# Taking gathered rows out of the matmuls of a graph network: maxima from the ring, products added on VectorE

**Profiler page.** How to read it: one execution, slowest core, us unless ns; L and a number is a source line. 1 busy time by engine, 2 the same in 40 slices (tenths; PEclk the granted TensorE clock), 3 DMA queues, 4 the chain that set the end, 5 groups by cost and what they waited for, 6 DMA issues and landing times.

```text
span 3254.9 us, 24361 instructions
## 1 busy us (share of the span) xinstructions
PE 2502.8 (77%) x6466; PEld 1198.2 (37%) x6466; DVE 1456.6 (45%) x3424; ACT 200.8 (6%) x447; POOL 2382.0 (73%) x2508
## 2 busy tenths in 40 slices
PE   8787666666665888787878788688888888888877
PEld 6532222222222533333333333363333333334335
DVE  2576555555555533333333333323333333333337
ACT  2100000000001500000000000010000000000005
POOL 7567777777776677777777777667777777777766
PEclk9888888888887999999999999899999999999999
DMA  8567666666665777777777777687777777777765
GB/s 285 188 225 240 224 226 223 221 221 214 211 212 175 245 241 245 247 243 242 241 241 242 241 246 245 200 282 240 256 246 248 252 247 255 247 251 247 247 210 153
DMA packets 261238, 762.04 MB, mean 234 GB/s; under 512 B 54675, under 2 KB 107774, under 8 KB 224622
## 3 DMA queue, kind: packets, MB, share of 16 engines
q0 software_dynamic: 120048, 327.78, 33.7%
q1 hardware_dynamic: 87678, 353.79, 28.4%
q10 hardware_dynamic: 53376, 78.93, 7.9%
HBM read 413.88 MB, written 346.40 MB: 234 GB/s over the span
## 4 chain that ended last, share of the span: by engine, by line
POOL 44%; DMA 19%; PE 17%; issue 16%; DVE 2%; ACT 2%; DVEq 0%; ACTq 0%; SPq 0%; POOLq 0%
POOL gath L590 43%; DMA gath<-table,src_sb 16%; PE edge_ps L869 5%; PE edge_ps L762 3%; PE edge_ps L846 3%; PE edge_ps L867 2%; PE side_ps L762 2%; POOL gath L617 1%; DVE hist L415 1%; ACT x_sb L702 1%; DMA gath<-runs,end_row 1%; PE edge_ps L770 1%; DMA table<-hist 1%; DVE hist L450 1%; ACT gath L702 1%
## 5 line engine op out<-in xcount | busy, mean ns | idle before, releaser
L590 POOL DMA_INDIRECT gath<-table,src_sb x2296 | 2172.8, 946 | 757.1 <-issue 651.6
L415 DVE SCALAR_TENSOR_TENSOR hist<-hist,lift,edge_ps 128x256 f32<-128x256 f32 x2346 | 1126.9, 480 | 1595.0 <-PE edge_ps L869 1162.4
L869 PE MATMUL edge_ps<-gath,ident 128*128 128x512 f32 x1564 | 848.4, 625 | 345.6 <-DMA gath<-table,src_sb 344.7
L867 PE MATMUL edge_ps<-w_e,he_sb 128*128 128x512 f32 x1564 | 817.3, 605 | 5.6 <-DMA he_sb<-in_he 5.1
L846 PE MATMUL edge_ps<-gath,ident 128*128 128x512 f32 x732 | 469.1, 765 | 282.4 <-DMA gath<-table,src_sb 247.7
L869 PEld LDWEIGHTS edge_ps<-gath,ident 128*128 128x128 f32 x1564 | 279.7, 193 | 826.2 <-DMA gath<-table,src_sb 597.9
L867 PEld LDWEIGHTS edge_ps<-w_e,he_sb 128*128 128x128 f32 x1564 | 296.5, 195 | 353.5 <-issue 336.8
L846 PEld LDWEIGHTS edge_ps<-gath,ident 128*128 128x128 f32 x732 | 151.9, 236 | 542.2 <-DVE hist L415 269.7
L660 ACT COPY hv_sb<-side_ps 128x256 f32<-128x256 f32 x147 | 54.8, 372 | 2790.2 <-PE side_ps L764 2790.2
L617 POOL DMA_INDIRECT gath<-runs,end_row x147 | 152.7, 1039 | 49.0 <-issue 43.3
L770 PE MATMUL edge_ps<-dst_f,onehot 128*128 128x512 f32 x200 | 78.0, 514 | 12.5 <-DVE onehot L338 12.5
(11 more groups left out here) (136 smaller groups left out, 1121.0 us busy)
## 6 DMA issues: line engine op xcount, KB each, us to landing
runs<-hist SPq DMA_DIRECT2D x285, 1024.0 KB, 5.2
he_sb<-in_he ACTq DMA_DIRECT2D x194, 256.0 KB, 3.1
gath<-table,src_sb POOLq DMA_INDIRECT x2296, 3.4
table<-hist SPq DMA_DIRECT2D x72, 256.0 KB, 3.6
back_T<-x1T ACTq DMA_DIRECT2D x98, 128.0 KB, 2.3
runs<-hist SPq DMA_DIRECT2D x33, 256.0 KB, 2.9
x_sb<-in_x SPq DMA_DIRECT2D x49, 128.0 KB, 4.7
back_T<-msgT ACTq DMA_DIRECT2D x49, 128.0 KB, 2.7
```

Source lines behind the costliest of these rows:

```text
L415: state = V.scalar_tensor_tensor(hist[:, s % H, :], hist[:, (s - 1) % H, :], lift[:, t:t + 1], edges, ALU.add, ALU.max)
L590: pool.indirect_dma_start(gath[:, ring_place(s) % G, :], None, a["x"] if s < RAW else tables[r], bass.IndirectOffsetOnAxis(src_sb[:, t:t + ...
L867: T.matmul(bank, he_sb[:, c % NHE, at:at + P], w_e[r - 1][:, :], start=True, stop=False)
L869: last = T.matmul(bank, ident[:, :], flat(edge_rows(s)), start=False, stop=True)
```

**Starting point.**

| what | before |
|---|---|
| median of 3 runs | 3258.68 us (3254.97 to 3260.43) |
| profiled execution, its time and its span | 3256.9 us, 3254.9 us |
| TensorE matmul busy | 2502.8 us (77%) |
| GpSimd busy | 2382.0 us (73%) |
| VectorE busy | 1456.6 us (45%) |
| ScalarE busy | 200.8 us (6%) |
| mean granted TensorE clock, as a share of full speed | 0.923 |
| chain that ended last: GpSimd, DMA, TensorE, issue | 44%, 19%, 17%, 16% |

**Computes.**

```python
# round 0
theta_x = (x_dst - x_src) @ theta_w.T + theta_b
phi_x = x_src @ phi_w.T + phi_b
e = jax.nn.relu(theta_x + phi_x)
out = jax.ops.segment_max(e, dst, num_segments=x.shape[0])
...
x = _layernorm(x + out)
# rounds 1 and 2
for W, b in ((W_u0, b_u0), (W_u1, b_u1)):
    m = jnp.concatenate([hv[src], he], axis=-1)
    m = jax.nn.relu(m @ W + b)
    msg = jax.ops.segment_max(m, dst, num_segments=n)
    hv = jnp.where(has_in, msg + hv, hv)
return jax.nn.relu(hv @ W_ro + b_ro)
```

**Modification.** Gathered rows no longer pass through TensorE. In round 0 VectorE's maximum reads the rows from the ring in SBUF for every step from 50 on, without a matmul. In rounds 1 and 2 TensorE writes only the edge products to PSUM, VectorE adds the PSUM bank to the two gathered rows in place, in the ring, and the maxima then read the ring. VectorE waits for the gathers itself, and a slot of the ring is free again once the maxima of its steps are done (`state_done`), not once TensorE has summed them.

```diff
+        def sums_to(s):
+            r, t = divmod(s, STRIDE)
+            if r == 0:
+                return min(t, RAW - 1) // GS + 1
+            return RAW // GS + (r - 1) * GROUPS + min(t // GS + 1, GROUPS)
...
-                    if s % GS == 0:
-                        dve.wait_ge(group_summed, groups_to(s))
+                    if t % 2 == 0 and (r > 0 or t >= RAW):
+                        dve.wait_ge(slot_filled(s), 2 * 16 * pairs_in_slot(s))
+                    if t % 2 == 0 and (r > 0 or t < RAW):
+                        dve.wait_ge(group_summed, sums_to(s))
+                    if t % 2 == 0 and r > 0:
+                        V.tensor_tensor(flat(edge_rows(s)), edge_bank(r, t), flat(edge_rows(s)), ALU.add)
                     V.drain()
-                    edges = edge_bank(r, t)[:, t % 2 * D:(t % 2 + 1) * D]
+                    if r == 0 and t < RAW:
+                        edges = edge_bank(r, t)[:, t % 2 * D:(t % 2 + 1) * D]
+                    else:
+                        edges = edge_rows(s - t % 2)[:, t % 2, :]
                     state = V.scalar_tensor_tensor(hist[:, s % H, :], hist[:, (s - 1) % H, :], lift[:, t:t + 1], edges,
                                                    ALU.add, ALU.max)
...
-                        pool.wait_ge(group_summed, groups_to(before if before < G else before + SPILL))
+                        pool.wait_ge(state_done, groups_to(before if before < G else before + SPILL))
...
-                    act.wait_ge(group_summed, groups_to(STRIDE + (n - NHE + 1) * HC - 1))
+                    act.wait_ge(group_summed, sums_to(STRIDE + (n - NHE + 1) * HC - 1))
...
-                    if g * GS >= 2 * EDGE_BANKS[0]:
+                    if 2 * EDGE_BANKS[0] <= g * GS < RAW:
                         pe.wait_ge(state_done, g - 2 * EDGE_BANKS[0] // GS + 1)
-                    for t in range(g * GS, (g + 1) * GS, 2):
-                        if t < RAW:
-                            last = multiply_raw(t // 2)
-                        else:
-                            wait_rows(t)
-                            last = T.matmul(edge_bank(0, t), ident[:, :], flat(edge_rows(t)), start=True, stop=True)
-                    last.then_inc(group_summed, 1)
+                    if g * GS < RAW:
+                        multiply_raw(g).then_inc(group_summed, 1)
...
-                        T.matmul(bank, he_sb[:, c % NHE, at:at + P], w_e[r - 1][:, :], start=True, stop=False)
-                        wait_rows(s)
-                        last = T.matmul(bank, ident[:, :], flat(edge_rows(s)), start=False, stop=True)
+                        last = T.matmul(bank, he_sb[:, c % NHE, at:at + P], w_e[r - 1][:, :], start=True, stop=True)
```

More of the change, by code:

```diff
@@ L828, in multiply_raw @@
                 return last
-            def wait_rows(s):
-                pe.wait_ge(slot_filled(s), 2 * 16 * pairs_in_slot(s))
             def first_rows():
```

**After the run.** New time over old: 1.0175, so slower.

The changed kernel took 3314.08 us in the median of 8 runs (3312.2 to 3317.2), the kernel before 3256.61 us beside it (3254.97 to 3260.43, 8 runs): slower by 57.5 us, a ratio of 1.0175 with a 95% interval of 1.0163 to 1.0186. The profiled execution of the changed kernel has a span of 3313.3 us, 58.4 us more than before.

What follows compares the result with a forecast made beforehand. The prediction took GpSimd's issue of the row gathers to bound the kernel. Held gathers (110 us) and later freeing of ring slots (some 5 us) gave 3259 + 115 = 3374 us, 8 in 10 between 3300 and 3460.

Steps and rivals of the forecast that it cites:

- Main cause: GpSimd's gathers that start while a VectorE maximum reads two SBUF tensors are held, costing 110 us on the path.
- the 115 us that were forecast: Whole kernel: the predicted loss, added to 3259 us to give 3374 us; slower had chance 0.89.
- Removing the identity matmuls gains next to nothing: On TensorE, off the path: removing them gains perhaps a microsecond or two at each end of a round.
- VectorE keeps up with the added sums: On VectorE: one 0.69 us PSUM addition and two 0.48 us maxima take 1.7 of 2.5 us per pair of steps.
- The mean loss of a gather: GpSimd gathers beside two 0.45 us reads in 2.5 us, starts spread evenly: 0.044 us each, taken as 0.048.
- Two small terms: Mean gather loss raised from 0.044 to 0.048 us for landings; some 5 us for later slot release early in round 0.
- The way to no loss, reads falling between starts: VectorE reads fall regularly between gather starts, none held: about 3252 us; chances were faster 0.05, same 0.06.

**Why the prediction had the direction right and the size wrong.**

**Main cause, as forecast.** The kernel became slower by 57.5 us (ratio 1.0175, 1.0163 to 1.0186) because nearly every maximum on VectorE now reads two SBUF tensors, and a row gather on GpSimd that starts in a certain stretch of such a read is held until the read is over. GpSimd issues gathers one after the other with some 0.3 us between, so this adds to the path: the 2296 gathers take 2232.5 us in place of 2172.8, which is 59.7 us. With nothing but the second operand of the old kernel's maxima moved from PSUM to SBUF, that kernel took 3315.51 us, 61.5 us more than before; with the sum of rounds 1 and 2 written to PSUM and their maxima reading it there, and all else of the change kept, the gathers of those rounds went back from 975 to 945 ns and the time to 3264.87 us, 10.9 us more than the old kernel beside it. The loss is half of the 115 us that were forecast.

**Removing the identity matmuls gains next to nothing: right.** TensorE's matmul time fell by 664 us and the time did not follow. GpSimd's idle time before the gathers is 758.0 us against 757.1. The span grew by 1.3 us less than the gathers did (58.4 against 59.7 us), and that is all that came back on balance.

**VectorE keeps up with the added sums: right.** It is busy 506 us of 800 in round 1, and its additions took 0.69 us each as estimated from a like one between the rounds. Splitting every maximum into two of half the columns added 306 us of VectorE work and made the changed kernel faster by 33.5 us, so VectorE's load is not what costs.

**The mean loss of a gather: the step that failed.** The prediction took a pair of reads of 0.45 us, let a gather be held from the first instant of a read, took 0.12 us off its end, and so had 0.33 us in which a start is held; the mean loss was 0.33 x 0.33 / 2.5 = 0.044 us. The length was not what failed: with the 0.486 us that a maximum took, the same sum gives 0.36 x 0.36 / 2.5 = 0.052 us, and 119 us in all. Nor was it the 0.12 us (126 ns measured). But a gather that starts in about the first 0.1 us of a maximum is not held either: 159 gathers with over 390 ns left of it took 945 ns. The prediction had gone by two instructions of 512 columns and 0.69 us, into which gathers started after 0.07 and 0.39 us; both gathers were held, so neither showed such a head. So 0.39 less 0.126, about 0.26 us, is the stretch that holds. The sum takes the square of that stretch, since both the chance to start in it and the mean loss there grow with its length: 0.26 x 0.26 / 2.5 = 0.027 us for a gather, times 2296 62 us, against 59.7 measured. The forecast's 101 us (2296 x 0.044), which it raised to 110, was the same sum with a stretch too long by a quarter. The run with halved maxima agrees with the square: two short stretches for each long one left 28.1 us of the 59.7.

**Two small terms: wrong.** The prediction raised the mean loss to 0.048 us because landings seemed to put the reads near the next start of a gather. The trace has starts at every place of the maximum, and the even spread alone gives the measured sum. That it comes so close is in part luck: by the two traces the gathers of round 0 lost 14.4 us (20 ns each), those of rounds 1 and 2 22.3 and 23.0 us (28 and 29 ns each), where the even spread has 27 ns in all rounds. The prediction also added 5 us for ring slots freed later at the start of round 0; GpSimd's waits there for other engines (100 to 330 us) were 34.9 us before and 32.0 us after.

**The way to no loss, reads falling between starts: it did not come.** 18.8% of the gathers (431 of 2296) took over 960 ns; an even spread of starts would have 2 x 0.26 / 2.56 = 20% (two maxima in a pair of steps, which took 2 x 800 / 626 = 2.56 us).

The Trainium skill, "SBUF — State Buffer", section "Who interferes with whom", says that a VectorE instruction with two SBUF inputs contends with a GpSimd instruction that reads SBUF, since its second input comes through a read interface that the two share, and that an instruction with at most one SBUF input, outside VectorE's two-port modes, does not. The traces agree: of the 905 gathers that began beside a maximum with a PSUM operand the longest took 962 ns, and those beside one with two SBUF operands took up to 1206 ns. The gather here has its indices in SBUF (`src_sb`); that it is the reading of these which is held was not tried.

**What to carry to other kernels.**

Where GpSimd's issue of indirect DMAs is the path, every VectorE instruction beside it should keep at most one tensor operand in SBUF: with the other in PSUM the gathers here stayed at 945 ns, and moving it to SBUF cost 61.5 us in 3254. If two SBUF operands can't be avoided and VectorE has time to spare, shorter instructions can lose less: halving the maxima cost 306 us of VectorE time and gave back 33.5 of the 57.5 us. Before work is moved off an engine, look for rows in which the issuing engine runs beside the very operand pattern that the move would bring, in the length that it would have, and with starts at several places of the instruction; the mean of single gathers, not a wait, is where such a cost shows.

**What the runs showed of the hardware that was not expected.**

- The hold doesn't cover the whole instruction. Of a maximum of 256 columns and 486 ns, only starts from about 0.1 to 0.36 us after its start were held; a held gather then ended about 0.82 us after the maximum's end, against 0.946 us for one that is free.
- It goes the other way too, with less effect: in the first 0.1 us it is the maximum that becomes longer. Of the changed kernel's maxima, 96 had a gather start between 40 and 95 ns after them; all of these maxima took 495 to 550 ns, where those without a start in their first 0.1 us had a mean of 484 ns, and none of the 96 gathers took over 955 ns (counted in its trace). One of them:

```profile
1513.62 0.50 DVE L428 SCALAR_TENSOR_TENSOR hist<-hist,lift,gath 128x256 f32<-128x256 f32 x1
1513.67 0.95 POOL L603 DMA_INDIRECT gath<-table,src_sb  x1 [0.30 <-issue]
```
- The additions, with one operand in PSUM and one in the ring, hold nothing, though they also write to the ring: 406 gathers of the changed kernel started beside one, with a mean of 945 ns, and the longest of them took 955 ns (counted in its trace).
